# Three of four image tiles taken apart into attention's first steps

**Profiler page.** How to read it: one execution, slowest core, us unless ns; L and a number is a source line. 1 busy time by engine, 2 the same in 40 slices (tenths; PEclk the granted TensorE clock), 3 DMA queues, 4 the chain that set the end, 5 groups by cost and what they waited for, 6 DMA issues and landing times.

```text
span 1139.9 us, 19279 instructions
## 1 busy us (share of the span) xinstructions
PE 991.2 (87%) x7000; PEld 822.3 (72%) x7000; DVE 681.2 (60%) x1505; ACT 592.0 (52%) x1108; POOL 731.4 (64%) x667
## 2 busy tenths in 40 slices
PE   0536986889898988898699999999999999999996
PEld 0213465777777777675588888888888888888885
DVE  5868665788888887666772544534444444344441
ACT  0112223787878788778453554444444445445442
POOL 3455244888888887889557566655766656656554
PEclk9968897999999999988899999999999999999998
DMA  8223689778887888720334644555445544455333
GB/s 220 74 74 116 132 197 130 123 131 145 139 149 131 147 140 128 131 85 30 120 84 74 141 91 113 107 108 116 82 110 109 106 115 86 110 119 96 75 55 37
DMA packets 105952, 127.62 MB, mean 112 GB/s; under 512 B 12289, under 2 KB 92161, under 8 KB 104833
## 3 DMA queue, kind: packets, MB, share of 16 engines
q1 hardware_dynamic: 81280, 92.81, 37.5%
q0 software_dynamic: 24576, 33.57, 18.0%
HBM read 79.67 MB, written 46.14 MB: 110 GB/s over the span
## 4 chain that ended last, share of the span: by engine, by line
PE 47%; POOL 1%; DVE 1%; issue 1%; ACT 0%; DMA 0%; POOLq 0%; DVEq 0%
PE y_ps L1378 15%; PE gate_ps L1356 15%; PE value_ps L1356 15%; PE xT_ps L1339 2%; POOL out L1311 1%; POOL x_rows L1301 0%; DVE hidden_lo L1460 0%; DMA x_rows<-normed_scratch,slot_row 0%; DVE xg_lo L1456 0%; DVE top_index L129 0%; DVE top_index_f L1491 0%; DVE hidden L1470 0%; ACT L1421 0%; DVE top L125 0%; DVE work L131 0%
## 5 line engine op out<-in xcount | busy, mean ns | idle before, releaser
L1311 POOL DMA_INDIRECT out<-y_rows,slot_row x128 | 204.9, 1601 | 176.2 <-ACT y_rows L1414 146.0
L344 POOL TENSOR_TENSOR probs_k<-probs_full,probs_k 128x512 f16<-128x512 f32 x192 | 222.5, 1166 | 66.4 <-ACT probs_k L806 64.1
L1470 DVE TENSOR_TENSOR hidden<-silu_g,value_ps 128x512 f32<-128x512 f32 x128 | 88.0, 687 | 294.2 <-PE value_ps L1356 160.9
L1421 ACT ACTIVATE silu_g<-gate_ps 128x512 f32<-128x512 f32 x128 | 76.5, 598 | 271.4 <-PE gate_ps L1356 271.4
L799 ACT ACTIVATE probs_full<-scoresT_ps,log 128x512 f32<-128x512 f32 x192 | 131.8, 686 | 87.3 <-PE scoresT_ps L603 72.9
L1301 POOL DMA_INDIRECT x_rows<-normed_scratch,slot_row x124 | 135.6, 1094 | 42.4 <-issue 37.2
L1378 PE MATMUL y_ps<-w_hi,hidden_hi 128*128 128x256 f32 x512 | 144.9, 283 | 1.2 <-DVE hidden_lo L1460 1.1
L1378 PE MATMUL y_ps<-w_hi,hidden_lo 128*128 128x256 f32 x512 | 144.5, 282 | 0.0
L1378 PE MATMUL y_ps<-w_lo,hidden_hi 128*128 128x256 f32 x512 | 144.4, 282 | 0.0
L806 ACT ACTIVATE probs_k<-probs_full 128x512 f16<-128x512 f32 x192 | 120.1, 626 | 0.0
L943 DVE TENSOR_REDUCE row_max<-scores_ps 128x2 f32<-128x512 f32 x128 | 86.9, 681 | 45.4 <-PE scores_ps L587 44.2
(11 more groups left out here) (232 smaller groups left out, 2372.2 us busy)
## 6 DMA issues: line engine op xcount, KB each, us to landing
w_raw<-in_L_ffn_w SPq DMA_DIRECT2D x48, 512.0 KB, 4.1
q_stack<-q_scratch SPq DMA_DIRECT2D x96, 128.0 KB, 4.9
k_stack<-k_scratch SPq DMA_DIRECT2D x96, 128.0 KB, 7.8
x_tile<-in_x SPq DMA_DIRECT2D x4, 1024.0 KB, 5.1
h_scratch<-rec_tile SPq DMA_DIRECT2D x4, 1024.0 KB, 3.9
hacc<-h_scratch SPq DMA_DIRECT2D x4, 1024.0 KB, 5.5
q_scratch<-q_hi SPq DMA_DIRECT2D x16, 256.0 KB, 2.4
q_scratch<-q_lo SPq DMA_DIRECT2D x16, 256.0 KB, 2.7
```

Of the source, the lines that this page charges most:

```text
L344: G.tensor_tensor(probs(b, 1, n), pf[N % 3][:].rearrange("p (a q) -> p a q", a=4 if n % 3 == 2 else 2), probs(b, 0, n), ALU.subtract).then ...
L1311: G.indirect_dma_start(out=rows, out_offset=bass.IndirectOffsetOnAxis(ap=sel.idx[:, c, j, e:e + 1], axis=0), in_=ys[U % 2][:, j, :], in_of ...
L1421: A.activation(sg[ft % 2][:], GP[ft % 2][:], ACT.Silu).then_inc(silu_done, 1)
L1470: V.tensor_tensor(hf[ft % 2][:], sg[ft % 2][:], VP[ft % 2][:], ALU.mult).then_inc(hf_done, 1)
```

**Starting point.**

| | us |
|---|---|
| median of 3 runs | 1138.15 (1136.15 to 1140.46) |
| profiled execution, time | 1141.65 |
| profiled execution, span | 1139.9 |
| TensorE busy | 991.2 (87%) |
| VectorE busy | 681.2 (60%) |
| GpSimd busy | 731.4 (64%) |
| ScalarE busy | 592.0 (52%) |

**Task.**

```python
for _ in range(3):
    cur, h, v, d = _dwt2(cur)              # Haar analysis, three levels
    details.append((h, v, d))
rec = cur * sigmoid(cur.reshape(B, -1) @ Wa + ba)
for (h, v, d), (Wd, bd) in zip(reversed(details), det_params):
    w = softmax(stack([h, v, d]).reshape(B, -1) @ Wd + bd)
    rec = _idwt2(rec, h * w[0], v * w[1], d * w[2])
h = rec
h = h + attention(layernorm(h))            # 16 heads of 16, causal
h = h + experts(layernorm(h))              # 16 experts, top 64 rows each
```

**Patch.** The work of a tile on VectorE is cut into `split`, ten `dot` pieces, `gate_args`, `gate_values` and `levels`. Tiles 0 and 1 run them in a row as before; for tiles 2 and 3 each step of attention from t = -29 and from t = -17 carries one `dot`, and the gates and levels come ten and eleven steps after the first. The quads of tiles 1 to 3 have steps of their own on TensorE and ScalarE, and the stores and reloads of a tile have separate steps on the DMA-issuing engine. There are three sets of band buffers in place of two. GpSimd's split of tile 3 moves from t = -18 to t = -32. The tile's buffers are taken by t % 3 in the quads too. The diff, cut to its core:

```diff
     FIRST, LAST = LN1, 12 * (B - 1) + RT + 1
-    CUT = (-18, -6)
-    SYN3 = (-5, -2, 1, 4)
+    DOTS = {2: -29, 3: -17}
+    SYN = {1: (-34, -28, -20, -19), 2: (-15, -13, -10, -8), 3: (-4, -1, 2, 5)}
+    STORE, FETCH = {1: -17, 2: -6, 3: 7}, {1: -12, 2: -4, 3: 9}
     IT, GR = 4, S // 8
...
                 g.wait_ge(x_in[t % 2], 16 * (t // 2 + 1))
-                if t >= 2:
-                    g.wait_ge(syn_left, 4 * (t - 1))
-                analysis(c, nc.gpsimd, X[t % 2], low[t % 2], band[t % 2], su_a, di_a)
+                if t >= 3:
+                    g.wait_ge(syn_left, 4 * (t - 2))
+                analysis(c, nc.gpsimd, X[t % 2], low[t % 3], band[t % 3], su_a, di_a)
                 c.wait()
...
             g.wait_ge(filled, 3)
-            ticks(FIRST, CUT[0])
+            ticks(FIRST, LN1 + 4)
             tile(3)
-            ticks(CUT[0], LAST + 1)
+            ticks(LN1 + 4, LAST + 1)
...
 
-            def tile(t):
+            def store(t):
                 sp.wait_ge(syn_left, 4 * (t + 1))
                 sp.dma_start(hv[t * P:(t + 1) * P], Y[t % 2][:].rearrange("p i w -> p (i w)")).then_inc(rec_out[t % 2], 16)
+
+            def fetch(t):
                 sp.wait_ge(rec_out[t % 2], 16 * (t // 2 + 1))
...
                 for t in range(t0, t1):
+                    for n in (1, 2, 3):
+                        if t == STORE[n]:
+                            store(n)
+                        if t == FETCH[n]:
+                            fetch(n)
                     if t == RAW:
...
                         pe.transpose(SR[1][:, P:2 * P], sel.wt[:, 0].rearrange("p i s -> p (i s)"), ident[:]).then_inc(w_ps, 1)
-                    if t in SYN3:
-                        synth(3, SYN3.index(t))
+                    for n in (2, 3):
+                        if t == DOTS[n] + 10:
+                            tile(n)
+                    for n in (1, 2, 3):
+                        if t in SYN[n]:
+                            synth(n, SYN[n].index(t))
                     if t == EX:
...
                 ins.then_inc(wt_ps, 1)
-            def synths(t):
-                for k in range(3):
-                    synth(t, k)
-                tile(t + 1)
-                synth(t, 3)
-
             tile(0)
-            synths(0)
+            for k in range(3):
+                synth(0, k)
+            tile(1)
+            synth(0, 3)
             pe.wait_ge(wt_lo, 3)
-            ticks(FIRST, CUT[0])
-            synths(1)
-            ticks(CUT[0], CUT[1])
-            synths(2)
             pe.wait_ge(rw1_in, 16)
-            ticks(CUT[1], LAST + 1)
+            ticks(FIRST, LAST + 1)
...
                         A.activation(rh[:, 14 * S:15 * S], rh[:, 14 * S:15 * S], ACT.Silu).then_inc(hid_done, 1)
-                    if t - 1 in SYN3:
-                        synth_left(3, SYN3.index(t - 1))
+                    for n in (2, 3):
+                        if t == DOTS[n] + 10:
+                            gates(n)
+                    for n in (1, 2, 3):
+                        if t - 1 in SYN[n]:
+                            synth_left(n, SYN[n].index(t - 1))
+                    for n in (2, 3):
+                        if t == DOTS[n] + 12:
+                            diagonals(n)
                     if t == MT:
...
 
-            def tile(t):
-                p = t % 2
-                v.wait_ge(x_in[p], 16 * (t // 2 + 1))
+            def split(t):
                 if t == 0:
+                    v.wait_ge(x_in[0], 16)
                     analysis(c, V, X[0], low[0], band[0], su, di)
...
                     v.wait_ge(tiles_split, t)
...
+            def dot(t, n):
+                low_, band_ = low[t % 3], band[t % 3]
+                if n == 0:
+                    if t == 0:
+                        v.wait_ge(ws_in, 16 * 3 * IT)
+                    else:
+                        v.wait_ge(arg_ready, t)
+                        v.wait_ge(low_done, t)
                         c.wait()
-                        col = 1 + 3 * (3 - l) + o
-                        ins = V.tensor_tensor_reduce(junk[:, :, 0:n], band_[l - 1][:].rearrange("p c r w -> p c (r w)"), wv_[:, o],
-                                                     1.0, 0.0, ALU.mult, ALU.add, part[:, col:col + 1])
-                        if (l, o) == (1, 2):
-                            ins.then_inc(part_done, 1)
-                        else:
-                            c.step(ins)
+                    c.step(V.tensor_tensor_reduce(junk[:, 0, 0:D // 8], low_[2][:, 0, :], wlow[:], 1.0, 0.0, ALU.mult, ALU.add, part[:, 0:1]))
+                    return
+                l, o = 3 - (n - 1) // 3, (n - 1) % 3
+                if t == 0 and n == 7:
+                    v.wait_ge(w_in, 16 * IT)
+                size = (8 >> l) * (D >> l)
+                wv_ = wlev[l - 1][:].rearrange("p c (k o) -> p o c k", o=3)
+                c.wait()
+                ins = V.tensor_tensor_reduce(junk[:, :, 0:size], band_[l - 1][:].rearrange("p c r w -> p c (r w)"), wv_[:, o],
+                                             1.0, 0.0, ALU.mult, ALU.add, part[:, n:n + 1])
+                if n == 9:
+                    ins.then_inc(part_done, 1)
+                else:
+                    c.step(ins)
+
+            def gate_args(t):
                 if t == 0:
...
                         slot_weights(V, sel, 0, SR[1][:, P:2 * P], ws_done)
-                    if t in (CUT[1], 0):
+                    for n in (2, 3):
+                        if t == DOTS[n]:
+                            split(n)
+                        if 0 <= t - DOTS[n] < 10:
+                            dot(n, t - DOTS[n])
+                        if t == DOTS[n] + 10:
+                            gate_args(n)
+                        if t == DOTS[n] + 11:
+                            gate_values(n)
+                            levels(n)
+                    if t in (-5, 0):
                         p = 1 if t else 2
...
             V.memset(shift[:], math.log(2048.0)).then_inc(filled, 1)
-            tile(0)
-            tile(1)
+            for t in range(2):
+                split(t)
+                for n in range(10):
+                    dot(t, n)
+                gate_args(t)
+                gate_values(t)
+                levels(t)
             v.wait_ge(c_in, 16 * 3)
             v.wait_ge(filled, 3)
-            ticks(FIRST, CUT[0])
-            tile(2)
-            ticks(CUT[0], CUT[1])
-            tile(3)
-            ticks(CUT[1], LAST + 1)
+            ticks(FIRST, LAST + 1)
```

More of the change, by code:

```diff
@@ L226, in front @@
             band, low, Y = [], [], []
-            for i in range(2):
+            for i in range(3):
                 band.append([tb(f"band{l}_{i}", [P, 3, 8 >> l, D >> l]) for l in (1, 2, 3)])
                 low.append([tb(f"low{l}_{i}", [P, 8 >> l, D >> l]) for l in (1, 2, 3)])
-                Y.append(tb(f"rec_tile{i}", [P, 8, D]))
+                if i < 2:
+                    Y.append(tb(f"rec_tile{i}", [P, 8, D]))
             diag = tb("gate_diag", [P, 6, P])
@@ L534, in _ @@
             sp.dma_start(X[1][:].rearrange("p i w -> p (i w)"), xv[3 * P:4 * P]).then_inc(x_in[1], 16)
-            tile(0)
-            ticks(FIRST, CUT[0])
-            tile(1)
-            ticks(CUT[0], CUT[1])
-            tile(2)
-            ticks(CUT[1], 8)
-            tile(3)
-            ticks(8, LAST + 1)
+            store(0)
+            fetch(0)
+            ticks(FIRST, LAST + 1)
             sp.wait_ge(h_out, 16 * B)
@@ L650, in synth @@
                 i, j = k // 2, k % 2
-                terms = ((ident[:], low[t % 2][0][:]), (diag[:, 3 * i], band[t % 2][0][:, 0]), (diag[:, 1 + 3 * j], band[t % 2][0][:, 1]),
-                         (diag[:, 2 + 3 * ((i + j) % 2)], band[t % 2][0][:, 2]))
+                terms = ((ident[:], low[t % 3][0][:]), (diag[:, 3 * i], band[t % 3][0][:, 0]), (diag[:, 1 + 3 * j], band[t % 3][0][:, 1]),
+                         (diag[:, 2 + 3 * ((i + j) % 2)], band[t % 3][0][:, 2]))
                 for m, (lhsT, src) in enumerate(terms):
@@ L909, in _ @@
                 A.activation(WT[m][0][:], wps[i], ACT.Copy).then_inc(wt_hi, 1)
[L910 to L915, removed]
             gates(0)
             diagonals(0)
-            synths_left(0)
+            for k in range(3):
+                synth_left(0, k)
+            gates(1)
+            synth_left(0, 3)
+            diagonals(1)
             act.wait_ge(c_in, 16 * 3)
             act.wait_ge(filled, 3)
[L922 to L925, removed]
-            ticks(CUT[1], LAST + 1)
+            ticks(FIRST, LAST + 1)
         @block.vector
@@ L1012, in tile @@
                     v.wait_ge(tiles_split, t)
[L1013 to L1026, removed]
-                        c.wait()
-                        col = 1 + 3 * (3 - l) + o
-                        ins = V.tensor_tensor_reduce(junk[:, :, 0:n], band_[l - 1][:].rearrange("p c r w -> p c (r w)"), wv_[:, o],
```

(9 more changed lines are left out.)

**Predicted.** The prediction took a chain through VectorE in program order to bound the kernel up to the first score product. Scores starting near 135 us would gain 8 us, nearly all reaching the end: 1130 us, range 1121 to 1140 us.

**Outcome.** The edit cost 0.62% of the run time.

The median of five runs is 1147.35 us (1140.73 to 1148.1), against 1137.82 us (1135.99 to 1140.46) for the kernel before: ratio 1.0062, 95% interval 1.0036 to 1.0088. Measured again on another occasion, ten runs gave 1143.51 us against 1139.14 us, ratio 1.0047 (1.0023 to 1.0070). So the change costs 4 to 10 us.

A forecast was written before the change was run, and what follows sets the result against it.

The forecast's parts named there:

- GpSimd could split tile 2 in idle time, and the first normalised rows would come 4 us earlier: Layer norm: GpSimd splits tile 2 while idle, off the power step at 77.41 us; first normalised rows some 4 us earlier.
- the split of tile 3 would delay xT_lo of batch 0: Before batch 0's projections: GpSimd's 15 us split, from about 74 us, holds batch 1's power step; xT_lo 9 us later.
- tile 2's levels would end 8 us behind xT_lo: VectorE after batch 0's xT_lo: xT_lo at about 91 us, tile 2's levels ending near 99 us.
- q_lo, k_lo and the levels of tile 3 would come 5 to 8 us earlier: VectorE before the scores: q_lo near 100 us, k_lo near 104, tile 3's levels near 125 in place of 133.
- the pieces by themselves would gain: VectorE: a tile's ten sums go between layer norm steps, no arithmetic removed; tile 3's levels near 125 us, not 133.
- a shift in the start of the scores reaches the end in full: From the scores on: TensorE is about nine tenths busy, so nearly all of the 8 us gain reaches the end.
- The other side that was named: Before the scores: split wait and VectorE's slowing cost 12 us more; scores at 148 us, time 1143 us; slower given 0.11.

**Why the prediction was wrong.**

The prediction was 1130 us, 8 us faster, with a range of 1121 to 1140 us; measured were 1147.35 us against 1137.82 (ratio 1.0062), and on the repeat 1143.51 against 1139.14 (1.0047).

**The main cause** is where GpSimd's two splits went, a split being its taking apart of an image tile into bands. The change starts the split of tile 2 at 43 us and not 61.5, against VectorE's ten sums of tile 1, and that of tile 3 at 80 us and not 97.5, against the sums of tile 2 and ahead of the layer norm's power step, GpSimd's power of the variance, for which VectorE waits. The changed kernel with both splits moved back behind these took 1138.75 us, ratio 0.9997 (0.9975 to 1.0019), against 1.0047 (1.0023 to 1.0070) with them where the change puts them. With only tile 2's split held back it took 1141.84 us and the scores started 4.8 us earlier than in the repeated run, with only tile 3's moved 1142.04 us and 3.9 us: both seem to have a part, though neither time by itself is clear of the noise. Three band buffers and the early split of tile 2 in the kernel before, with nothing else of the change, took 1140.67 us against 1138.71, within the uncertainty. Moving tile 3's split takes away two costs at once, the slowing of VectorE and its wait of 3.8 us for the power step; no run parts them.

- **That GpSimd could split tile 2 in idle time, and the first normalised rows would come 4 us earlier: wrong, and this is the step that failed.** The idle time was GpSimd's, but VectorE had its sums there, and the sum that gave the forecast had no term for their slowing. The ten sums of tile 1 took 18.2 us and not 10.2 and ended at 61.7 us and not 54.3, TensorE waited 5.19 us for them ahead of the last quad of tile 0, and the rows came in at 77.5 us and not 70.9. The wait for the power step did shrink, from 6.15 to 1.09 us, but the normalisation then ran beside the next split, for 3.54 us and not 0.74, so the rows were normalised at 85.2 us and not 79.6.
- **That the split of tile 3 would delay xT_lo of batch 0 (the part of the transposed rows that its projections wait for): right in mechanism, too small.** It was to run from 74 us for 15 us, with xT_lo at 91 us. It ran from 79.7 to 101.7 us, 22 us, as the sums slowed it too, and xT_lo came at 103.7 us, 22 us later than before and not 9.
- **That tile 2's levels would end 8 us behind xT_lo: about right.** Out of the way of GpSimd, the gates and levels took 7.0 us and not 14.0, and ended 6.3 us after xT_lo began. But they ended at 110.0 us and not 99, as xT_lo was late.
- **That q_lo, k_lo and the levels of tile 3 would come 5 to 8 us earlier: wrong.** q_lo came at 111.6 us (before 108.4), k_lo at 117.1 us (before 109.2), tile 3's levels ended at 137.1 us (before 133.0), and the scores started at 147.0 us (before 143.5), on the repeat at 148.9.
- **That the pieces by themselves would gain: not so.** The forecast said itself that the chain passes through VectorE and that no arithmetic goes, and yet it had tile 3's levels 8 us earlier. In the kernel before VectorE waited for others only 4.5 us between 82 and 133 us, so there was little to win in that stretch but what it loses beside GpSimd. With both splits out of the way of the sums the scores started at 143.4 us, where they started before. Tile 3's split then met the gates and levels of tile 2, as in the kernel before (14.0 us in both), and pieces set between TensorE's products made VectorE wait in program order, 4.5 us for k_lo, whose product stood behind a quad. With that quad put behind the k projection the time was 1137.53 us against 1138.71, ratio 0.9988 (0.9973 to 1.0003), and VectorE's waits came to 6.3 us in place of 6.8, now 3.0 of them for the v projection.
- **That a shift in the start of the scores reaches the end in full: not shown.** Starts of 148.9, 144.9, 144.1 and 143.4 us went with medians of 1143.5, 1142.0, 1141.8 and 1138.8 us. The order is the same, the sizes are not, these starts are from one profiled execution each, and runs of one kernel scatter by 6 to 11 us. In the profile of the repeated run the scores started 5.4 us later than in that of before, the experts only 1.1 us later; where the rest went is open.
- **The other side that was named**, the wait behind GpSimd's split and VectorE's slowing, was this mechanism, with the scores at 148 us and a time of 1143 us. For the repeat its size was right (148.9 and 1143.5 us). What failed was its weight: the forecast gave 0.62 to a gain of over 0.5%.

Open: the first measurement had four of five runs near 1147 us, 4 us above the repeat's median. The execution that was profiled then was the fifth, at 1140.73 us, so no trace shows where those 4 us went.

**What to carry to other kernels.**

An engine's idle time is free for work only if what runs beside it on other engines doesn't slow down: look up what VectorE does in the same stretch before GpSimd's work is pulled forward. A further buffer takes a wait away that may have kept two engines apart by accident. Where one engine has few waits (4.5 us in 51 here), cutting its work into pieces between others' steps has little to gain, and each piece with a wait in program order can cost.

**What the runs showed of the hardware.**

In these traces the slowing of VectorE goes with the length of the GpSimd operation beside it, not with that of VectorE's own: a sum of 128x32 took 0.19 us alone and 1.56 us beside GpSimd's 128x1024 addition, one of 128x96 took 0.28 us and 2.02 us beside the next addition of that size, while those of 128x1536 took 2.23 to 2.27 us alone and 2.34 to 2.55 us beside GpSimd's short ones. Then it is GpSimd that pays: its 128x128 additions took 2.29 us and not 0.45, and its split of a tile 22 us and not the 15.5 that it takes in the kernel before.
